# Full attention as one unrolled stream with equal halves, four experts of the selected layer prepared early, and own slots for empty rows of two expert mixtures

**Profiler page.** One profiled execution on the slowest core, in us unless ns is written; L12 is line 12 of the kernel. 1 busy time (PEld: TensorE's weight loads), 2 busy tenths in 40 slices (PEclk: granted clock), 3 DMA queues, 4 the chain that ended last, 5 costly groups with the idle time before them and its releaser, 6 DMA issues. The chain is left out here.

```text
span 2964.4 us, 35684 instructions
## 1 busy us (share of the span) xinstructions
PE 2417.0 (82%) x12778; PEld 1646.5 (56%) x12778; DVE 1300.7 (44%) x2346; ACT 826.3 (28%) x1584; POOL 604.3 (20%) x742
## 2 busy tenths in 40 slices
PE   4999889577867796799888848999797887599995
PEld 3444344445545574798765535555565444466664
DVE  4777420456554473765341234545324343422222
ACT  1555421143211422433143213332232111122221
POOL 4011000423331253422015530000101000122222
PEclk7999889689887796799889958999786897599998
DMA  3000000100000303000112230000000001511113
GB/s 75 1 1 1 3 27 0 27 1 1 1 1 13 105 5 98 1 1 1 63 50 65 75 86 1 1 1 1 11 24 1 0 0 64 196 55 33 33 29 104
DMA packets 49148, 92.97 MB, mean 31 GB/s; under 512 B 18106, under 2 KB 33478, under 8 KB 47208
## 3 DMA queue, kind: packets, MB, share of 16 engines
q1 hardware_dynamic: 30016, 55.52, 5.8%
q0 software_dynamic: 15728, 26.42, 3.5%
q10 hardware_dynamic: 3256, 9.00, 1.0%
HBM read 68.13 MB, written 22.78 MB: 31 GB/s over the span
## 5 line engine op out<-in xcount | busy, mean ns | idle before, releaser
L593 PE MATMUL m_ps<-m_w,m_xt 128*128 (+1 forms) x744 | 294.0, 536 | 0.4 <-issue 0.4
L942 DVE TENSOR_TENSOR m_hid<-m_act_g,m_ps 128x229 f32<-128x229 f32 (+1 forms) x168 | 64.6, 384 | 387.9 <-ACT m_act_g L762 387.9
L627 PE MATMUL m_ps<-m_w,m_ht 114*128 (+2 forms) x744 | 182.2, 385 | 16.1 <-ACT m_y L783 15.8
L593 PEld LDWEIGHTS m_ps<-m_w,m_xt 128*128 128x128 f32 (+1 forms) x744 | 134.7, 192 | 101.9 <-issue 86.3
L3011 DVE TENSOR_REDUCE ta_mx<-ta_ps_s 128x2 f32<-128x1024 f32 x128 | 150.8, 1219 | 49.6 <-PE ta_ps_s L2854 49.5
L1734 PE MATMUL sb_ps<-sb_uh,s_abc 128*128 128x276 f32 x768 | 152.8, 296 | 5.9 <-POOL sb_ul L1840 5.9
L627 PEld LDWEIGHTS m_ps<-m_w,m_ht 114*128 114x128 f32 (+2 forms) x744 | 133.5, 190 | 38.0 <-issue 22.8
L699 POOL DMA_INDIRECT s_y<-m_y,m_slot x84 | 83.0, 988 | 331.6 <-ACT m_y L783 310.8
L2969 ACT ACTIVATE ta_pt<-ta_ps_s 128x1024 f32<-128x1024 f32 x128 | 124.6, 1023 | 67.2 <-PE ta_ps_s L2870 66.3
L1734 PEld LDWEIGHTS sb_ps<-sb_uh,s_abc 128*128 128x128 f32 x768 | 124.7, 192 | 7.2 <-POOL sb_ul L1840 3.9
L762 ACT ACTIVATE m_act_g<-m_ps 128x229 f32<-128x229 f32 (+2 forms) x186 | 65.7, 353 | 173.4 <-PE m_ps L593 173.4
(11 more groups left out here) (752 smaller groups left out, 5282.5 us busy)
## 6 DMA issues: line engine op xcount, KB each, us to landing
m_w<-in_m_w SPq DMA_DIRECT2D x8, 2144.0 KB, 9.1
m_w<-in_m_w SPq DMA_DIRECT2D x1, 5120.0 KB, 17.7
f_w<-in_f_w SPq DMA_DIRECT2D x27, 128.0 KB
tx_w<-in_L_txt_w SPq DMA_DIRECT2D x2, 1024.0 KB, 6.0
s_extra<-f_zero SPq DMA_DIRECT2D x1, 2016.0 KB
s_rows<-f_rows SPq DMA_DIRECT2D x2, 1008.0 KB
f_rows<-s_extra SPq DMA_DIRECT2D x1, 2016.0 KB
s_rows<-m_rows ACTq DMA_DIRECT2D x6, 336.0 KB
```

What stands on the lines that cost most here:

```text
L593: mm = nc.tensor.matmul(ps[0:n, u_bank(q, c), 0:2 * (f1 - f0)], xt[q % 2][:, k, 0:n], both[:, :, k, f0:f1], start=(k == 0), stop=(k == KD ...
L627: mm = nc.tensor.matmul(ps[0:n, Y_BANK, 0:D], ht[q % 2][0:FT[f], f, 0:n], of[0:FT[f], f * D:(f + 1) * D], start=(f == 0), stop=(f == NF - 1))
L942: v.tensor_tensor(hid[q % 2][:, f0:f1], act_g[q % len(act_g)][:, f0:f1], ps[:, u_bank(q, c), f1 - f0:2 * (f1 - f0)], ALU.mult).then_inc(hi ...
```

**Starting point.**

- median of 3 runs (lowest to highest): 2958.31 us (2955.45 to 2960.87)
- the profiled execution, its time and its span: 2966.25 us, 2964.4 us
- busy over the span: PE 2417.0, VectorE 1300.7, ScalarE 826.3, GpSimd 604.3 us
- first projections of the attention's fourth batch: from 2435.93 us
- attention, 2260 to 2440 us: PE busy, mean granted clock: 146.5 of 180 us, 0.87
- layer 1 mixture, 1620 to 1700 us: PE busy, granted clock: 67.9 of 80 us, 1.00
- layer 3 mixture, its last two scatters: 3.71 us from 2926.54, 3.13 us from 2931.00

**Reference program.**

```python
def _L0_ffn_ref(x, ...):                 # x = layernorm(h)
    sh = _ln(silu(x @ sw1.T + sb1) * (x @ sw2.T + sb2)); shared_out = sh @ sw3.T + sb3
    x_moe = x[index_b, index_t]          # 512 tokens
    top1_idx = argmax(expert_scores + exp_bias)
    z = _ln(silu(h1) * h2)               # h1, h2 of every expert
    out_all = einsum('meh,edh->med', z, ew3) + eb3
    return shared_out.at[index_b, index_t].set(shared_w * shared + expert_w * out_all[top1_idx])

def _L3_attn_ref(x, g_norm, w_qkv, b_qkv, w_proj, b_proj):
    h = exact_rmsnorm(x, g_norm)
    q, k, v = jnp.split(h @ w_qkv + b_qkv, 3, axis=-1)
    q = ternary_rope(q); k = ternary_rope(k)
    scores = jnp.einsum('bsd,btd->bst', q, k) * scale      # one head of 256, no mask
    attn = softmax(scores * LN3)
    o = jnp.einsum('bst,btd->bsd', attn, v)
    return o @ w_proj + b_proj + residual

def _L3_ffn_ref(x, Ws, bs, Wg, Wu, Wd):  # layer 1 alike, 192 hidden features and a shared expert
    topk_w, topk_idx = top_k(x @ Ws + bs, 2)
    y = (silu(x @ Wg[e]) * (x @ Wu[e])) @ Wd[e]            # 688 hidden features, for the chosen e
    return sum of softmax(topk_w) * y
```

**Patch.** The full attention is unrolled into one list of units over all batches. Projections Q, K and V of the next batch stand between the T and S units of this one, its first two score tiles between O and Y. Products are cut into 275 and 275 columns (one padded column; Y keeps 549), whose extra column is zero or is taken out of the softmax sum. `v` and `prob_t` have two buffers by batch, the copy of `x` is gone, the residual is added by GpSimd, the rotation takes four VectorE instructions for each of Q and K instead of six, and two small copies that carried semaphores are gone. The selected layer prepares the shared expert and experts 0 to 2 before the rows are copied, and the others over the first three units; each unit waits for as many experts as it uses; the zero fill of `s_extra` is issued after the rows are stored; the read-back comes in five pieces with a semaphore each. In the mixtures rows without a token get places of their own behind the others in `s_y`, and a scatter no longer waits for the one before it. The diff, cut (of the body of the attention only the new lines):

```diff
                     fetch(j + X_RING)
                 pool.wait_ge(y_copied, n_shared + j + 1)
-                if j > 0:
-                    pool.wait_ge(y_stored[(j - 1) % RING], 16 * ((j - 1) // RING + 1))
+                if j == 0:
+                    pool.wait_ge(slots_ready, 1)
                 nc.gpsimd.indirect_dma_start(dram["s_y"], bass.IndirectOffsetOnAxis(
                     ap=routes.slot[:, j:j + 1], axis=0), y[j % RING][:], None).then_inc(y_stored[j % RING], 16)
             for i, (lo, hi) in enumerate(tails):
...
             chain.step(v.tensor_copy(value[:], ps[:, S_BANK, 0:M]))
-            v.tensor_copy(routes.slot[:], value[:])
+            chain.step(v.tensor_scalar(slots[:], value[:], 0.0, None, ALU.is_equal))
+            chain.step(v.tensor_tensor(spare[:], spare[:], slots[:], ALU.mult))
+            chain.step(v.tensor_tensor(slots[:], spare[:], value[:], ALU.add))
             v.tensor_copy(routes.gate[:], ps[:, S_BANK, M:2 * M])
             chain.step(v.tensor_scalar(late[:], value[:], float(NT + 1), float(-NT), ALU.is_ge, ALU.mult))
             chain.step(v.scalar_tensor_tensor(value[:], value[:], -1.0, late[:], ALU.add, ALU.add))
             v.tensor_scalar(routes.token[:], value[:], 0.0, None, ALU.max).then_inc(routes_ready, 1)
+            v.tensor_copy(routes.slot[:], slots[:]).then_inc(slots_ready, 1)
 
             def hidden(q, c):
                 dve.wait_ge(silu_done, q * NC + c + 1)
@@ -1099,7 +1110,8 @@
...
     ends = [u for u in range(NU) if units[u][0] == "D" or units[u][2] == THIRDS - 1]
-    prepared = [list(range(0, 3)), list(range(3, 6)), list(range(6, NE))]
+    early = [NE, 0, 1, 2]
+    prepared = [[3, 4], [5, 6], [7]]
     of_end = {u: n for n, u in enumerate(ends)}
...
                 sp.dma_start(a, b).then_inc(landed, 16)
             w.sync(sp)
-            sp.wait_ge(zeroed, 1)
-            blank = dram["s_extra"][0:NT, :].rearrange("(p t) d -> p t d", t=RT)
-            for lo, hi in LANES:
-                sp.dma_start(blank[lo:hi], zero[lo:hi].to_broadcast([hi - lo, RT, D])).then_inc(blanked, 16)
             view = dram["s_rows"].rearrange("(t p) d -> p t d", p=RN)
             for n in range(2):
                 sp.wait_ge(rows_copied, half * (n + 1))
@@ -1208,11 +1216,17 @@
                     sp.dma_start(view[lo:hi, half * n:half * (n + 1), :],
                                  rows[lo:hi, half * n:half * (n + 1), :]).then_inc(stored, 16)
             sp.wait_ge(stored, 64)
+            sp.wait_ge(zeroed, 1)
+            blank = dram["s_extra"][0:NT, :].rearrange("(p t) d -> p t d", t=RT)
+            for lo, hi in LANES:
+                sp.dma_start(blank[lo:hi], zero[lo:hi].to_broadcast([hi - lo, RT, D])).then_inc(blanked, 16)
             sp.wait_ge(scattered, 16 * SEL_T)
             back = dram["s_extra"][0:NT, :].rearrange("(t p) d -> p t d", p=RN)
-            for lo, hi in LANES:
-                sp.dma_start(rows[lo:hi], back[lo:hi]).then_inc(fetched, 16)
-            sp.wait_ge(fetched, 32)
+            for i, (t0, t1) in enumerate(groups):
+                for lo, hi in LANES:
+                    sp.dma_start(rows[lo:hi, t0:t1, :], back[lo:hi, t0:t1, :]).then_inc(fetched[i], 16)
+            for i in range(len(groups)):
+                sp.wait_ge(fetched[i], 32)
 
         @block.tensor
         def _(pe):
...
             def up(u):
                 kind, t, q = units[u]
-                pe.wait_ge(w.low_done, 1 if u < FIRST_S else NE + 1)
+                if u < FIRST_S:
+                    pe.wait_ge(w.low_done, len(early))
+                else:
+                    pe.wait_ge(w.low_done, min(3 * (q or 0) + 4, NE + 1) if kind == "S" else NE + 1)
                 if u >= 2:
...
                 for n, (o, wt) in enumerate(((h1(u), w.w1), (h2(u), w.w2))):
@@ -1330,8 +1347,8 @@
                 if 0 <= i - TURN < NU:
                     turn(i - TURN)
             pe.wait_ge(hid_done, NU)
-            pe.wait_ge(fetched, 32)
             for i, (lo, hi) in enumerate(groups):
+                pe.wait_ge(fetched[i], 32)
                 if i >= 3:
                     pe.wait_ge(extra_added, (i - 2) * KD)
...
             ac = nc.scalar
             ln.scalar(nc, act)
+            w.scalar(act, early)
             for t in range(RT):
                 act.wait_ge(rows_turned, t + 1)
                 ac.copy(rows[:, t, :], ps[0:RN, t % 3, 0:D]).then_inc(rows_copied, 1)
-            w.scalar(act, [NE])
 
             def silu(u):
...
                 if 0 <= i - OUT < NU:
                     take_out(i - OUT)
                 if i < FIRST_S:
-                    w.vector(dve, prepared[i], 1 + 3 * i if i < 2 else 7)
+                    w.vector(dve, prepared[i], len(early) + 2 * i)
                 if i == FIRST_S + 1:
...
-    pad = (-NU) % SLOTS
+    units = [(kind, 0, t) for kind in "QK" for t in range(KD)] + [("V", 0, t) for t in range(NTL)] \
+        + [("S", 0, 0), ("S", 0, 1)]
+    for b in range(NB):
+        spare = [(kind, b + 1, t) for kind in "QK" for t in range(KD)] + [("V", b + 1, t) for t in range(NTL)]
+        ahead = [("S", b + 1, 0), ("S", b + 1, 1)]
+        if b + 1 == NB:
+            spare, ahead = [], []
+        for t in range(2, NTL):
+            units += spare[t - 2:t - 1] + [("T", b, t - 2), ("S", b, t)]
+        units += spare[3:4] + [("T", b, NTL - 2)] + spare[4:6] + [("T", b, NTL - 1)] + spare[6:8]
...
+        def halves(u, rows=P):
+            return slot(u)[0:rows].rearrange("p (c n) -> p c n", c=2)[:, :, 0:HALF]
+
+        def two(t):
+            return t.rearrange("p (c n) -> p c n", c=2)
+
+        def wait_taken(engine, u):
+            if u in act_count:
+                engine.wait_ge(act_took, act_count[u])
+            else:
+                engine.wait_ge(dve_took, dve_count[u])
...
+            po = nc.gpsimd
+            po.memset(a.x[:, :, NT:NT + 1], 0.0).then_inc(padded, 1)
+            po.memset(a.prob_t[:, :, :, S:S + 1], 0.0).then_inc(prob_padded, 1)
+            for b in range(NB):
+                for k in range(KD):
+                    at = slice(b * S, (b + 1) * S)
+                    po.tensor_tensor(g.h[:, k, at], g.h[:, k, at], g.xn[:, k, at], ALU.add).then_inc(residual, 1)
...
+            mm_ = nc.tensor.matmul
+
+            def project(u):
+                kind, b, t = u
+                if b == NB - 1:
+                    pe.wait_ge(padded, 1)
+                col = (0 if kind == "Q" else D) + t * P
+                for c in range(2):
+                    at = b * S + c * HALF
+                    for k in range(KD):
+                        mm = mm_(halves(u)[:, c, :], a.w[:, k, col:col + P], a.x[:, k, at:at + HALF],
+                                 start=(k == 0), stop=(k == KD - 1))
+                mm.then_inc(filled, 1)
+
...
+                kind, b, t = u
+                lo, rows = tiles[t]
+                if t == 0:
+                    pe.wait_ge(roped, 3 * (b + 1))
+                for c in range(2):
+                    for k in range(KD):
+                        mm = mm_(halves(u, rows)[:, c, :], a.rot[:, 0, k, lo:lo + rows],
+                                 a.rot[:, 1, k, c * HALF:(c + 1) * HALF], start=(k == 0), stop=(k == KD - 1))
+                mm.then_inc(filled, 1)
+
+            def turn(u):
+                kind, b, t = u
+                rows = tiles[t][1]
+                pe.wait_ge(prob_done, b * NTL + t + 1)
+                for j, (js, jr) in enumerate(tiles):
+                    mm = nc.tensor.transpose(slot(u)[0:jr, j * P:j * P + rows],
+                                             a.prob[0:rows, (b * NTL + t) % 2, js:js + jr], g.ident[0:rows, 0:rows])
...
+            def combine(u):
+                kind, b, t = u
+                if t == 0:
+                    wait_taken(pe, ("O", b, KD - 1))
+                for c, (lo, hi) in enumerate(cuts):
+                    for k in range(KD):
+                        mm = mm_(slot(u)[:, c * 512:c * 512 + hi - lo], a.wp[:, k, t * P:(t + 1) * P],
+                                 a.out[:, k, lo:hi], start=(k == 0), stop=(k == KD - 1))
+                mm.then_inc(filled, 1)
+
+            fill = {"Q": project, "K": project, "V": values, "S": scores, "T": turn, "O": outputs, "Y": combine}
+            for n, u in enumerate(units):
+                if n >= SLOTS:
+                    wait_taken(pe, units[n - SLOTS])
+                fill[u[0]](u)
...
+            def rotate(b):
+                cos, sin = (a.rope[:, n:n + 1, :].to_broadcast([P, KD, S]) for n in range(2))
+                for c, kind in enumerate("QK"):
+                    wait_taken(dve, (kind, b, KD - 1))
+                    x, r = a.raw[:, c, :, 0:S], a.rot[:, c, :, 0:S]
+                    chain.step(ve.tensor_tensor(a.turned[:], x, sin, ALU.mult))
+                    chain.step(ve.tensor_tensor(r, x, cos, ALU.mult))
+                    first = ve.tensor_tensor(r[:, 0], r[:, 0], a.turned[:, 1], ALU.subtract)
```

(199 more changed lines are left out.)

90 lines of the change are left out of this document (16 added, 74 removed).

**Predicted.** The last attention was taken as bound by TensorE with holes, layer 1's mixture by scatters waiting for each other, layer 3's blocks by matmuls. The sum 62 + 15 + 6 + 9 = 92 us gave 2866 us, range 2841 to 2895.

**Outcome.** Change in run time: -4.0%.

The changed kernel takes 2839.55 us (median of 4 runs, 2831.53 to 2845.20) against 2957.13 us: a ratio of 0.9599, 95% interval 0.9571 to 0.9626, so 117.6 us or 4.0% less. The forecast was 2866 us, range 2841 to 2895. The profiled execution took 2842.91 us, its span is 2841.1 us.

The account below looks back on a forecast made before the run.

Parts of the forecast that it names:

- Holes of the attention: Last attention: projections of the next batch before the turned tiles cut TensorE's 48 us idle to about 15, giving 32 us.
- Clock: Last attention: a denser TensorE is granted more than the 0.87 of before, about 10 us.
- Columns: Last attention: two 275-column instructions take 496 ns, against 562 ns for 512 and 37; 17 us, 20 at full clock.
- Layer 1's mixture: Layer 1's mixture: with own places for empty rows scatters overlap, 15 us, and some 3 us at its end.
- Layer 3's mixture: End of layer 3's mixture: last two scatters no longer queue, some 3 us; its matmul-bound blocks gain nothing else.
- The selected layer: Selected layer: read-back in pieces hides 5 of 11.1 us, early experts take most of 7.0 us; 9 us together.
- The way to a slower kernel: Last attention: unrolled stream serialises on VectorE with its 9 us rotation, loses 25 us a batch, giving about 2985 us.

**Why the prediction had the right direction and was too small.**

The main cause of the 117.6 us is the full attention: with it alone changed the kernel takes 2884.7 us, 0.9735 of before, which is 78 us; the mixtures alone give 32 us (0.9892) and the selected layer alone 10 us (0.9965). The forecast had 62, 21 and 9, in all 92, and 2866 us; the measured 2839.55 us lie 1.5 us below its range. Two terms of the sum were far too small: the clock in the attention, put at 10 us where about 21 came, and layer 1's mixture, put at 18 us with its tail, where its stage shrank by 39 us with the mixtures alone changed.

**Holes of the attention, forecast 32 us: right.** It was said that projections of the next batch in front of the turned tiles would leave 15 us of TensorE's idle time. Length less busy time was 45.1 us before and is 13.6 us after, 31.5 us less. With the batches put in turn again, and all else of the new attention kept, the kernel took 2894.7 us, 55 us more, and TensorE waited again 1.9 us in front of most turned tiles.

**Clock, forecast 10 us: this step was mis-sized.** The forecast said that a denser TensorE is granted more than the 0.87 of before, and that came; its 10 us were worked out from no row. TensorE's busy time in the attention fell by 39.5 us, from 205.9 to 166.4. The shorter instructions are worth 18 us of that at full clock, so about 21 us are the clock. How much of it belongs to the order depends on what else is in place. With the new stream but the old pieces of 512 and 37 or 38 columns, busy time was 176.4 us for nearly the same columns as before, 29.5 us less, at a granted clock of 0.98 against 0.87. With the new pieces in both kernels, the new order in place of batches in turn was worth only 13.4 us of busy time (179.9 to 166.4, at 0.89 and 0.95), and part of that lies behind waits of up to 6.1 us that the kernel before does not have.

Where the clock fell, the products behind the idle time ran long. Timeline of the kernel before; the same 40 instructions of the two O units took 12.04 us in the filled stream with the same pieces:

```profile
2351.66 2.33 PE L3501 MATMUL a_ps<-g_ident,a_prob 128*128 128x128 f32 x10 [1.91 <-DVE a_tmp L3595]
2354.44 14.29 PE L3508 MATMUL a_ps<-a_prob_t,a_v 128*128 128x512 f32 x40 [0.45 <-ACT a_prob_t L3543]
```

But not each hole brought it down. With the new pieces and the batches in turn, the O units behind the same holes of 1.9 us ran at full clock, where 10.80 us is what they took in the filled stream:

```profile
2306.27 10.88 PE L3545 MATMUL a_ps<-a_prob_t,a_v 128*128 128x275 f32 x40 [0.50 <-ACT a_prob_t L3589]
```

In the same batch of that kernel it was the score products behind a 6.13 us wait that ran long, 16 instructions in 6.67 us, where 8 of them took 2.02 us a little later. Why the holes of 1.9 us cost clock in the kernel before and not there is open.

In the changed kernel TensorE is full from 2240 to 2340 us and the clock at its upper level:

```profile
2240.00:2340.00 100.00, 99.77 (x439) 71.59 (x438) 56.92 (x116) 22.89 (x56) 0.00 (x0) 1.00 0.00 1
```

The Trainium skill, "TensorE: Matmul & The Clock Gate", its part on the HAM clock gate, has the array at 1.2 GHz after idle time and at 2.4 GHz when busy; by that rule, filling a hole can pay twice, for the hole and for the matmuls behind it. The traces agree as a whole: 0.87 with the holes, 1.00 in the filled stretch.

**Columns, forecast 20 us: near at full clock, and only part of it arrived.** The price of a pair was near the forecast's (62 to 75 ns at full clock against its 66), 18 us in all. That was partly luck: the forecast had 562 ns for a pair of before and 496 ns for two halves, and in the projections they step by 540 and 465 ns, so both were too high by much the same. With the pieces put back to 512 and 38 columns the kernel took 2849.5 us, 10 us more, and TensorE's busy time in the stage was 10.0 us more; the rest went into a lower clock in the last batch, and the granted clock was 0.95 with the halves against 0.98 without.

**Layer 1's mixture, forecast 15 us in the blocks and 3 us in the tail: this step failed.** ScalarE's wait for scatters was the right one to name. With the mixtures alone changed the stage shrank by 39.0 us (315.5 to 276.5), and with the wait for the scatter before put back the kernel was at 2959.0 us, all of the gain gone. The size was read from the wrong row, the 15.1 us in which TensorE waited by name. Matmuls are shown busy while they are held apart, so the spacing tells more. The kernel before, its timeline of TensorE in the first blocks, when the ring of four buffers was not yet full:

```profile
1579.35 1.03 PE L627 MATMUL m_ps<-m_w,m_ht 96*128 x4
...
1581.95 1.03 PE L627 MATMUL m_ps<-m_w,m_ht 96*128 x4
```

A block takes 2.60 us; the scatters of the kernel before stood 3.15 to 4.5 us apart, and TensorE fell back to their pace. From the first to the last down product of the blocks it was 128.6 us (1579.35 to 1707.98), and in the changed kernel it is 104.7 us (1572.90 to 1677.62): 24 us, not 15. The tail was read from layer 3, where a block of matmuls is some 8 us long and the scatters keep up. In layer 1 GpSimd ran four blocks behind, and the queue drained one round trip at a time after the last product. The kernel before, timeline of the end, rows of TensorE, GpSimd and the first read-back:

```profile
1707.98 2.07 PE L627 MATMUL m_ps<-m_w,m_ht 96*128 x4 [2.04 <-ACT m_y L783]
1711.53 0.97 POOL L699 DMA_INDIRECT s_y<-m_y,m_slot  x1 [2.63 <-ACT m_y L783]
1715.39 0.97 POOL L699 DMA_INDIRECT s_y<-m_y,m_slot  x1 [2.89 <-DMA s_y<-m_y,m_slot]
1719.07 0.97 POOL L699 DMA_INDIRECT s_y<-m_y,m_slot  x1 [2.71 <-DMA s_y<-m_y,m_slot]
1722.94 0.97 POOL L699 DMA_INDIRECT s_y<-m_y,m_slot  x1 [2.90 <-DMA s_y<-m_y,m_slot]
1726.12 4.06 SPq L499 DMA_DIRECT2D m_rows<-s_y  x10
```

The changed kernel, the same place:

```profile
1677.62 1.12 PE L632 MATMUL m_ps<-m_w,m_ht 96*128 x4 [0.76 <-ACT m_y L789]
1677.65 0.97 POOL L705 DMA_INDIRECT s_y<-m_y,m_slot  x1 [0.91 <-ACT m_y L789]
1679.53 0.97 POOL L705 DMA_INDIRECT s_y<-m_y,m_slot  x1 [0.91 <-ACT m_y L789]
1682.00 3.91 SPq L504 DMA_DIRECT2D m_rows<-s_y  x10
```

From the last product's start to the first read-back it is 18.1 us before and 4.4 us after, 13.8 us against the 3 forecast. The 24 and the 13.8 us are 38 of the 39.0 us. The waits of the kernel before, 1590 to 1725 us, had a row that told it, GpSimd idle 8 times for the landing of its own scatter:

```profile
POOL s_y L699 <- DMA s_y<-m_y,m_slot: 15.1, 8, 2.9
```

The Trainium skill, "DMA: Bandwidth & Descriptors", in its anatomy of a DMA on the GpSimd path, puts a fixed cost of about 2.0 us on each and most of it on the receipt of the write. The traces agree roughly: the median from issue to landing of a scatter is 2.4 us. Scatters one at a time stood no closer than 3.15 us, of which 0.97 us is GpSimd's issue.

In the profiled execution of the changed kernel the mixture gained only 29.5 us. Some 7 us of the difference to 39.0 are 72 small products that count and place the tokens: they took 15.65 us in place of 4.25 + 4.25 us, at half of the clock (0.50 against 1.00 granted, that is 1.2 against 2.4 GHz). Among the eight kernels profiled here these products ran at full clock in four, the kernel before among them, and slowly in the other four, the kernel before with the selected layer alone changed among them. So this is not an effect of the change to the mixture.

**Layer 3's mixture, forecast 3 us: its tail gave less.** Its matmuls bound it, as said. From the start of the last down product to the first read-back it is 8.0 us before (2926.25 to 2934.20) and 6.1 us after (2805.23 to 2811.35), so the tail gave 1.8 us. From the end of the attention to the end of the span the kernel is 5.2 us shorter; the other 3.4 us lie mostly ahead of that product, where nothing was forecast, and are in the range in which unchanged code moves.

**The selected layer, forecast 9 us: the sum was right, one of its two steps was not.** The stage is 9.6 us shorter, and with it alone changed the kernel took 2951.5 us, ratio 0.9965. The wait for the read-back fell from 11.1 to 5.4 us, as forecast. The wait for the selected rows fell only from 7.0 to 5.1 us, where most of it was expected to go. The wait for the normalised units, 9.2 us before, stayed at 9.3.

**The way to a slower kernel did not come.** The rotation on VectorE between the takes of V and O hid behind the O units: TensorE was busy 99.8 of 100 us (2240 to 2340 us). The time given for that way was also mis-added: 25 us lost in each of four batches on top of the forecast 2866 us are 2966 us, and not about 2985.

**What to carry to other kernels.**

When an engine is held back by a chain elsewhere, compare the spacing of its work with the spacing at a moment when nothing holds it. Here its named idle time was 15.1 us and the loss in the blocks 24 us, and a full ring of four buffers added four scatters, one landing at a time, behind the last product. Filling holes of TensorE with work of the next batch pays for the holes and can pay again by the clock: here 31.5 us of idle time, and 13 to 30 us of busy time, depending on the size of the pieces. So do not price the clock and the columns as terms that simply add. Give writes that nobody reads places of their own, if the alternative is to wait for each one to land.

**What the runs showed of the hardware.**

- Indirect stores one at a time were 3.15 to 3.18 us apart at the end of the blocks when each row had a place of its own, and 3.6 to 3.9 us when the rows without a token all went to one row. Issued without waiting they kept 2.60 us together with one gather each, with GpSimd idle for only 0.33 us before a scatter.
- The granted clock undid part of what shorter instructions gave, by an amount that differed between executions: behind the same three holes the last 40 O products with 275 columns took 15.46 us in the changed kernel and 12.26 us in the kernel with the attention alone changed (10.80 us at full clock), where the longer ones took 12.12 us, at full clock. The cause of that is open.
- Three changes in separate stages multiplied to 0.9596 where the whole had 0.9599. The intervals together leave some 20 us either way, so a small effect of one stage on another is not ruled out.
